# Gathering every edge's row from a joint table in three stages of a graph network kernel

## The edit

`src_x1`, `x2_rows` and `x3s_rows` become three parts of one table in DRAM, and `h2_src` and `h2s_rows` two parts of another. The index of an edge without a picked row now points to its own row in the first part instead of past the bound, so that every edge gathers one row. In the mean and convolution stages the gather writes to a new buffer `got`, and ScalarE scales it into `xs` behind the gather (scale 1 for picked rows); the loads of `a0r`, and in the output stage those of `f_xs`, are gone. ScalarE's place for that scaling within its program is another one too, and TensorE's turn waits for `x_ok`.

```diff
-        def local_put(V, which, aff, stage, b, s, aff_ok, staged):
-
-            t = b * (2 * TG) + s * TG
-            if which is not None:
-                V.tensor_copy(aff[s][:], local[which][:, bass.ds(t, TG), :]).then_inc(aff_ok, 1)
-            V.tensor_copy(stage[s][:], i_pick[:, bass.ds(t, TG)]).then_inc(staged, 1)
-
-        def local_rows(act, i, s, a0_in, aff_ok, x_ok, xs, a0r, aff):
-
-            act.wait_ge(a0_in[s], 16 * i + 16)
-            take(act, aff_ok)
+        def put_picks(V, index, stage, b, s, staged):
+
+            V.tensor_copy(stage[s][:], index[:, bass.ds(b * (2 * TG) + s * TG, TG)]).then_inc(staged, 1)
+
+        def scaled_rows(act, b, s, picked, x_ok, xs, got, which):
+
+            act.wait_ge(picked[s], 64 * b + 64)
             for j in range(TG):
-                last = nc.scalar.activation(xs[s][:, j, :], a0r[s][:, j, :], ACT.Identity,
-                                            bias=aff[s][:, j, 1:2], scale=aff[s][:, j, 0:1])
+                last = nc.scalar.activation(xs[s][:, j, :], got[s][:, j, :], ACT.Copy,
+                                            scale=local[which][:, bass.ds(b * (2 * TG) + (s * TG + j), 1)])
             last.then_inc(x_ok, 1)
...
(mean stage, GpSimd)
-                    bound = gp.to_reg(EP - 1)
-                    with gp.Fori(0, BODIES) as i:
+                    bound = gp.to_reg(2 * EP - 1)
+                    for s in range(2):
+                        take(gp, staged)
+                        picks(gp, bound, layer_rows[0:2 * EP], got, stage, picked, s)
+                    with gp.Fori(0, BODIES - 1) as i:
                         for s in range(2):
+                            gp.wait_ge(x_ok, 2 * i + (1 + s))
                             take(gp, staged)
-                            take(gp, x_ok)
-                            gp.nop().then_inc(a0_free, 1)
-                            picks(gp, bound, x2_rows, xs, stage, picked, s)
+                            picks(gp, bound, layer_rows[0:2 * EP], got, stage, picked, s)
(mean stage, ScalarE)
-                    for s in range(2):
-                        local_rows(act, 0, s, a0_in, aff_ok, x_ok, xs, a0r, aff)
 
                     def both(i, o, s, nxt, more):
-                        if more > 1:
-                            local_rows(act, i + (1 + o), nxt, a0_in, aff_ok, x_ok, xs, a0r, aff)
+                        if nxt is not None:
+                            scaled_rows(act, i + o, nxt, picked, x_ok, xs, got, 0)
                         take(act, var)
...
-                    skewed(act, (0, 1), lambda s: local_rows(act, 1, s, a0_in, aff_ok, x_ok, xs, a0r, aff), both,
-                           peel=2)
+                    skewed(act, (0, 1), lambda s: scaled_rows(act, 0, s, picked, x_ok, xs, got, 0), both, peel=2)
(mean stage, VectorE)
+                    def put_next(b, s):
+                        dve.wait_ge(picked[s], 64 * b + 64)
+                        put_picks(V, i_pick, stage, b + 1, s, staged)
...
                     def both(i, o, s, nxt, more):
-
+                        if more > 1:
+                            put_next(i + o, nxt)
                         take(dve, back)
(mean stage, TensorE)
                     def front(b, s):
-                        pe.wait_ge(picked[s], 64 * b + 64)
+                        pe.wait_ge(x_ok, 2 * b + (1 + s))
                         turn(b_s[s], xs[s]).then_inc(turned, 1)
(convolution stage, GpSimd and ScalarE)
-                    def pick(s):
+                    def pick(b, s):
+                        if not isinstance(b, int) or b:
+                            gp.wait_ge(x_ok, 2 * b + (s - 1))
                         take(gp, staged)
-                        take(gp, x_ok)
-                        gp.nop().then_inc(a0_free, 1)
-                        picks(gp, bound, x3s_rows, xs, stage, picked, s)
+                        picks(gp, bound, layer_rows, got, stage, picked, s)
...
                         nc.scalar.activation(xsT[s][:], b_s[:], ACT.Copy).then_inc(s_copied, 1)
                         if more:
-                            local_rows(act, b + 1, s, a0_in, aff_ok, x_ok, xs, a0r, aff)
+                            scaled_rows(act, b + s, 1 - s, picked, x_ok, xs, got, 1)
(output stage, SyncE, GpSimd and VectorE)
-                        if more > 1:
-                            take(sp, xs_free)
-                            load_h2(i + (1 + o), nxt)
...
-                    def pick(i, s):
-                        gp.wait_ge(h2_in[s], 16 * i + 16)
+                    def pick(b, s):
                         take(gp, staged)
-                        picks(gp, bound, h2s_rows, xs, stage, picked, s)
+                        if not isinstance(b, int) or b:
+                            take(gp, xs_free)
+                        picks(gp, bound, hidden_rows, xs, stage, picked, s)
...
                     def front(b, s, more):
+                        if more:
+                            dve.wait_ge(picked[s], 64 * b + 64)
+                            put_picks(V, i_pick, stage, b + 1, s, staged)
                         dve.wait_ge(d_in[s], 32 * b + 32)
                         take(dve, turned)
                         if more:
-                            local_put(V, None, None, stage, b + 1, s, None, staged)
                             V.nop().then_inc(xs_free, 1)
```

More of the change, by code:

```diff
@@ L127, in gnn_kernel @@
         dinv_row = dram("dinv_row", (1, EP))
-        src_x1 = dram("src_x1", (EP, D))
+        layer_rows = dram("layer_rows", (3 * EP, D))
+        src_x1, x2_rows, x3s_rows = [layer_rows[n * EP:(n + 1) * EP] for n in range(3)]
         e1_rows = dram("e1_rows", (EP + 1, D))
@@ L131, in gnn_kernel @@
         x1_rows = dram("x1_rows", (EP, D))
[L132 to L135, removed]
+        hidden_rows = dram("hidden_rows", (2 * EP, D))
+        h2_src, h2s_rows = hidden_rows[0:EP], hidden_rows[EP:2 * EP]
         z_rows = dram("z_rows", (EP, D))
@@ L167, in gnn_kernel @@
         i_pick = sb(main, "i_pick", [P, NT + 2 * TG], I32)
+        i_pick3 = sb(main, "i_pick3", [P, NT + 2 * TG], I32)
         i_srcout = sb(main, "i_srcout", [P, NT + 2 * TG], I32)
@@ L188, in gnn_kernel @@
         places_put = sem(main, "places_put")
-        local = [sb(main, f"local{n}", [P, NT, 2]) for n in range(2)]
+        local = [sb(main, f"local{n}", [P, NT]) for n in range(2)]
         dx = two(sb, main, "dx", [P, TG, D])
@@ L798, in _ @@
                     nc.gpsimd.iota(entry_i[:], pattern=[[P, NT]], base=1, channel_multiplier=1)
-                    for t in (i_src, i_dst, i_out, i_pick, i_srcout, k_add, k_out, k_dst, k_pick):
+                    for t in (i_src, i_dst, i_out, i_pick, i_pick3, i_srcout, k_add, k_out, k_dst, k_pick):
                         nc.gpsimd.memset(t[:, NT:NT + 2 * TG], 0)
@@ L1897, in gnn_kernel @@
         with Phase(nc) as st:
-            t1, t2, t3, t4, vv, ve = [sb(st, f"q_t{n}", [P, NT]) for n in range(6)]
+            t1, t2, t3, t4, t5, vv, ve = [sb(st, f"q_t{n}", [P, NT]) for n in range(7)]
             root = [sb(st, f"q_root{n}", [P, NT]) for n in range(2)]
@@ L1914, in _ @@
                     V.nop().then_inc(q_var, 1)
-                    ch.link(V.tensor_scalar(t4[:], t2[:], float(NONE + 1), None, ALU.mult))
+                    V.tensor_scalar(t5[:], t2[:], -1.0, 1.0, ALU.mult, ALU.add)
+                    ch.link(V.tensor_tensor(t4[:], t1[:], t2[:], ALU.mult))
+                    ch.link(V.scalar_tensor_tensor(out=t4[:], in0=t5[:], scalar=float(EP), in1=t4[:], op0=ALU.mult,
+                                                   op1=ALU.add))
                     V.scalar_tensor_tensor(out=i_pick[:, 0:NT], in0=place, scalar=-1.0, in1=t4[:],
+                                           op0=ALU.add, op1=ALU.add)
+                    ch.link(V.scalar_tensor_tensor(out=t4[:], in0=t5[:], scalar=float(EP), in1=t4[:], op0=ALU.mult,
+                                                   op1=ALU.add))
+                    V.scalar_tensor_tensor(out=i_pick3[:, 0:NT], in0=place, scalar=-1.0, in1=t4[:],
                                            op0=ALU.add, op1=ALU.add)
@@ L1921, in _ @@
                     V.tensor_tensor(i_srcout[:, 0:NT], t1[:], t3[:], ALU.add)
-                    for n in range(2):
-                        ch.link(V.memset(local[n][:, :, 1], 0.0))
                     take(dve, q_root)
                     for n in range(2):
-                        ch.link(V.reciprocal(local[n][:, :, 0], root[n][:]))
+                        ch.link(V.reciprocal(local[n][:], root[n][:]))
+                        ch.link(V.tensor_tensor(local[n][:], local[n][:], t2[:], ALU.mult))
+                        ch.link(V.tensor_tensor(local[n][:], local[n][:], t5[:], ALU.add))
                     ch.close()
@@ L1938, in gnn_kernel @@
         with Phase(nc) as st:
-            a0r, xs, x2r, y, outr = [two(sb, st, n, [P, TG, D]) for n in ("m_a0r", "m_xs", "m_x2r", "m_y", "m_outr")]
```

(95 more changed lines are left out.)

## The computation

```python
def _L2_gnn_ref(edge_feats, src, dst):
    msg = edge_feats[src]
    s = jax.ops.segment_sum(msg, dst, num_segments=n)
    cnt = jax.ops.segment_sum(jnp.ones((src.shape[0],), edge_feats.dtype), dst, num_segments=n)
    h_new = s / jnp.maximum(cnt, 1.0)[:, None]
    return ALPHA * edge_feats + (1.0 - ALPHA) * h_new
...
def gcn_conv(x, W, b, src, dst, n_nodes):
    loop = jnp.arange(n_nodes, dtype=src.dtype)
    s = jnp.concatenate([src, loop])
    d = jnp.concatenate([dst, loop])
    deg = jax.ops.segment_sum(jnp.ones(d.shape[0], x.dtype), d, num_segments=n_nodes)
    dinv = jnp.where(deg > 0, jax.lax.rsqrt(deg), 0.0)
    h = x @ W
    norm = (dinv[s] * dinv[d])[:, None]
    out = jax.ops.segment_sum(h[s] * norm, d, num_segments=n_nodes)
    return out + b
...
x = _layernorm(x + _L1_gnn_ref(...), axis=-1)
x = _layernorm(x + _L2_gnn_ref(x, src, dst), axis=-1)
x = _layernorm(x + _L3_gnn_ref(x, edge_index, ...), axis=-1)
```

## The kernel as it stood

| | |
|---|---|
| median of 3 runs | 5580.07 us (5574.4 to 5580.73) |
| the profiled execution: its own time, its span | 5586.38 us, 5584.7 us |
| busy: TensorE, VectorE, ScalarE, GpSimd | 49%, 65%, 40%, 57% of the span |
| mean stage, 4080 to 4441 us | 361 us; VectorE 213.04, ScalarE 180.78, GpSimd 199.05 us busy; granted clock 0.50 |
| convolution stage, 4441 to 5045 us | 604 us; TensorE 439.64, VectorE 412.98, ScalarE 363.02, GpSimd 413.41 us busy; granted clock 0.92 |
| output stage, 5045 to 5584 us | 539 us; VectorE 203.69, ScalarE 98.44, GpSimd 399.18 us busy; granted clock 0.50 |

### Profiler output for the unedited kernel

One profiled execution on the slowest core, in us unless ns is written; L12 is line 12 of the kernel. 1 busy time (PEld: TensorE's weight loads), 2 busy tenths in 40 slices (PEclk: granted clock), 3 DMA queues, 4 the chain that ended last, 5 costly groups with the idle time before them and its releaser, 6 DMA issues. The chain is left out here.

```text
span 5584.7 us, 70078 instructions
## 1 busy us (share of the span) xinstructions
PE 2764.2 (49%) x12793; PEld 1787.2 (32%) x12793; DVE 3626.3 (65%) x13358; ACT 2224.2 (40%) x4741; POOL 3174.6 (57%) x3076
## 2 busy tenths in 40 slices
PE   0000000177787876555537888888722277771111
PEld 0000000044455554333324444444422255551111
DVE  6767655366787886555546887888756577773343
ACT  0000000055565664333325666666555466661111
POOL 5666437555554554777764333433145467766776
PEclk9999999999999998777768898888855599995555
DMA  4565130022466887666644433434345456653332
GB/s 71 100 126 101 9 9 3 19 78 76 136 168 148 161 160 137 121 123 118 120 86 105 106 104 99 106 102 106 71 112 143 126 165 169 171 161 83 87 92 75
DMA packets 944538, 593.81 MB, mean 106 GB/s; under 512 B 195727, under 2 KB 864053, under 8 KB 944424
## 3 DMA queue, kind: packets, MB, share of 16 engines
q1 hardware_dynamic: 624778, 429.98, 26.8%
q0 software_dynamic: 118400, 109.99, 13.3%
q10 hardware_dynamic: 201296, 53.20, 6.2%
HBM read 416.97 MB, written 264.73 MB: 122 GB/s over the span
## 5 line engine op out<-in xcount | busy, mean ns | idle before, releaser
L1559 POOL DMA_INDIRECT b_rows<-node_ext,b_stage x400 | 409.8, 1025 | 641.8 <-POOLq L78 518.0
L1221 POOL DMA_INDIRECT h_rows<-e_rows,h_stage x400 | 408.7, 1022 | 245.4 <-issue 108.4
L344 PE MATMUL ps_dh<-dxT,w1s 128*128 128x512 f32 x784 | 450.5, 704 | 88.7 <-PEq L78 88.6
L353 PE MATMUL ps_do<-w2s,dh 128*128 128x128 f32 x3136 | 406.2, 283 | 0.0
L1237 POOL DMA_INDIRECT node_ext<-h_outr,h_stage_add x200 | 319.6, 1598 | 133.0 <-POOLq L78 81.8
L353 PEld LDWEIGHTS ps_do<-w2s,dh 128*128 128x128 f32 x3136 | 368.7, 193 | 48.0 <-issue 48.0
L331 ACT ACTIVATE dh<-ps_dh,b1s 128x512 f32<-128x512 f32 x392 | 268.2, 686 | 198.1 <-ACTq L78 197.4
L1475 POOL DMA_INDIRECT m_xs<-x_rows,m_stage x200 | 199.1, 995 | 258.8 <-POOLq L78 213.4
L320 ACT ACTIVATE dn<-dx,db,dr 128x128 f32<-128x128 f32 x784 | 322.4, 481 | 22.9 <-ACTq L78 22.3
L545 POOL DMA_INDIRECT rec_src<-rb_moved,rb_stage x200 | 198.4, 992 | 192.9 <-POOLq L78 135.1
L1221 POOL DMA_INDIRECT h_rows<-node_ext,h_stage x200 | 199.4, 997 | 158.7 <-POOLq L78 94.9
(11 more groups left out here) (401 smaller groups left out, 9087.6 us busy)
## 6 DMA issues: line engine op xcount, KB each, us to landing
dx<-in_x SPq DMA_DIRECT2D x196, 256.0 KB
out<-dy SPq DMA_DIRECT2D x196, 256.0 KB, 2.1
node_ext<-in_x ACTq DMA_DIRECT2D x50, 1000.0 KB, 8.4
e_rows<-h_outr SPq DMA_DIRECT2D x100, 256.0 KB
h_keep<-keep_src SPq DMA_DIRECT2D x150, 128.0 KB
h_e1r<-e_rows SPq DMA_DIRECT2D x50, 256.0 KB, 4.5
h_e2r<-e_rows SPq DMA_DIRECT2D x50, 256.0 KB, 5.4
src_x<-b_normal SPq DMA_DIRECT2D x50, 256.0 KB
```

Of the source, the lines that this page charges most:

```text
L344: nc.tensor.matmul(ps_dh[c][:], w1s[:, c * D:(c + 1) * D], dxT[s][:], start=True, stop=True)\
L353: last = nc.tensor.matmul(ps_do[:, j * P:(j + 1) * P], dh[s][:, c, j * P:(j + 1) * P], w2s[:, c, :], start=False, stop=(j == TG - 1 and c ...
L1221: gp.indirect_dma_start(rows[s][:, j, :], None, table, bass.IndirectOffsetOnAxis(ap=stage[s][:, j:j + 1], axis=0), bounds_check=bound, oob ...
L1559: gp.indirect_dma_start(rows[par][:, k, j, :], None, node_ext[0:N], bass.IndirectOffsetOnAxis(ap=stage[par][:, k, j:j + 1], axis=0), bound ...
```

## Measured

New time over old: 1.0278, so slower.

The changed kernel takes 5733.78 us (5728.96 to 5737.02) against 5579.59 us on the same chips: 1.0278 of the time before, 95% interval 1.026 to 1.0295. That is 154 us slower.

A forecast was written before the change was run, and what follows sets the result against it. The prediction took a closed ring through ScalarE's scaling to bound the mean stage, at 10.85 us a tile. Its sum was 5580 + 203 - 5 + 3, about 5780 us, range 5735 to 5810.

The forecast's parts named there:

- That the ring is closed, and that no gather lies on it: Mean stage: scaling waits on an earlier layernorm, closing a loop that hides GpSimd's gathers and their landing; slower 0.95.
- The size of the ring, 10.85 us a tile: Mean stage: scaling 1.65, turn to y 2.22, y to layernorm 5.34, layernorm to scaling 1.55, semaphore 0.1 us; 4.05 more.
- The other two terms: Mean stage: 2.22 us from the turn's start to y, and some 1.55 us from layernorm to the next scaling.
- 50 rounds at the full price: Mean stage: 4.05 us more a tile, counted over 50 tiles, some 203 us more.
- The output stage unchanged: Output stage: GpSimd's eight gathers and scatters, 1.3 us apart, set 10.4 us a tile, so 0 us change.
- The convolution stage 5 us faster: Convolution stage: scaling is a tile ahead of its turn; copies leaving VectorE's path save 5 us.
- 3 us for the step before the mean stage: The step ahead of the mean stage was to cost 3 us more.
- The rival that the prediction named: Mean stage: no closed loop; GpSimd's four gathers set 5.2 us a tile, 80 us less, 5500 us; faster had 0.03.

## Review

### Why the direction was right and the time was not

**The main cause.** In the mean stage the change made ScalarE scale the rows of tile k+1 only behind the layernorm of tile k-1, and directly ahead of what depends on it: the turn of k+1, behind which TensorE turns tile k back, y, scan, statistics and layernorm of tile k, and then the next scaling. That closed ring is 10.28 us a tile in the timeline, where the stage ran at 6.8 before, and the turns of that stage (TensorE's transposing of the gathered rows, 50 tiles) went from 333.5 to 499.5 us. With the scaling moved one tile further ahead, and all gathers and arithmetic kept, the kernel took 5522.87 us instead of 5733.78; with only TensorE's two turns exchanged it took 5634.64 us. The stage follows the ring: cut, it runs at 5.9 us a tile; with two steps out of it (8.29 us in the timeline), the turns take 403.9 us. The Trainium skill's page "PSUM — Partial Sum Buffer", section "Engine vs sequencer instructions", says that the queues of ScalarE, VectorE and GpSimd are strict first in, first out, and that matmuls run in program order; the exchanged turns, 99 us, and the moved scaling, 211 us, agree with that: an instruction that waits holds all behind it, ready or not.

**That the ring is closed, and that no gather lies on it:** right. The prediction gave 0.95 to slower on this. With the gathers cut back to the picked rows (30.4 MB less; the other edges' own rows are left out) the kernel took 5732.67 us, no difference, and ScalarE waited for a gather 11.1 us in all of the changed kernel's mean stage.

**The size of the ring, 10.85 us a tile:** this is the step that failed (its terms add up to 10.86), together with the count of rounds below. It took the scaling at the 1.65 us that four instructions with scale and bias columns took before, plus 0.1 us for the signal, for which no row stood; the new ones have no bias column (385 instead of 478 ns each, 1.26 us for four), the signal takes 0.05 us, and the turn starts 1.31 us after the scaling. It took y to layernorm at the old 5.34 us, with two copies between y and scan, of which the change drops one and moves the other off that stretch; it is 5.20 us. The other two terms, 2.22 us from turn to y and 1.55 us from layernorm to the next scaling, came out as forecast. Together 10.28 instead of 10.85 us, 0.57 us in each of 48 rounds, 27 us. With the bias column put back the kernel took 5757.03 us, 23 us more, the turns 17.9 us more, so the bias column's share (0.37 us a round) is shown by a run; the shares of the signal and of the copies are read from the traces alone. The diff showed the missing bias column and the moved copies. The Trainium skill's page "ScalarE: Activation LUTs", section "What ACT_TABLE_LOAD costs", says that each operand which is a pointer to a column adds about 93 ns to an activation; the two traces agree: 478 less 385 is 93 ns.

**50 rounds at the full price:** also too many, and a step that failed as well. The first two scalings have no layernorm between them, so the second turn comes 5.2 us behind the first, and the 49 intervals from first to last turn hold 48 full rounds: 48 times 10.28 and 5.2 make 498.7 us to the start of the last turn, and its last matmul starts 0.7 us later. The prediction multiplied by 50 both the new round and the old, and so took 203 us for what is 166. About 27 of these 37 us are the ring's size, the rest is this. They are the larger part of the 46 us between the forecast and the time; the small terms for the convolution stage and for the step before the mean stage, both of which came out lower than forecast, are the rest.

**The output stage unchanged:** right, its turns went from 501.2 to 499.2 us. GpSimd's eight instructions, each some 1.3 us behind the last, set it at 10.2 us a tile, and the load that was taken away had stood ahead of its need.

**The convolution stage 5 us faster:** the sign was right, the size half: its turns took 10.5 us less, and 6.7 to 10.6 us less over the profiles of the changed kernel and its four variants. In that stage ScalarE scales a tile ahead of the turn that needs it, so no ring arises; a copy of scales is gone from VectorE, and the copy of indices stands ahead of a wait rather than behind. From the addition that precedes the scan to the scan VectorE takes 0.61 instead of 0.75 us, 7 us in 50 tiles. That these copies make the 10.5 us is argued from the traces and not tried by a run; the shorter scaling there (1.27 instead of 1.65 us) is a rival that is not ruled out.

**3 us for the step before the mean stage:** not to be seen; the first turn of the mean stage came 0.6 us earlier than before. The first turn came between 4079.6 and 4088.9 us in the profiles of the changed kernel and its four variants, whose work ahead of it is nearly the same, so 3 us could not be seen either way.

**The rival that the prediction named**, an open ring and 5500 us, was not what this kernel does, but nearly what it does with the scaling a tile further ahead: 5522.87 us. So the change as a whole, with that one order mended, is 57 us faster than the kernel before, and the order that it came with cost 211 us.

### What to carry to other kernels

Where a step moves to another place in an engine's program, follow one item's signals through all engines until they come back to that step, and count each in-order engine's earlier instructions as links: where that ring is longer than what any engine needs for itself, its length, and not anyone's busy share, is the time of a tile, as the 10.28 us here. Scaling one tile further ahead costs no instruction but one signal, and was worth 4.3 us a tile here (turns of 499.5 against 287.9 us). When the ring is priced, price each instruction in its new form, with the operands that the diff gives it, and count the rounds at both ends.

### What the runs showed of the hardware

An indirect DMA's time on GpSimd did not depend on how many of its 128 rows it moved: 997 ns (median) with full gathers and with those that skip most rows, and 1.3 us from one to the next either way.

A packet in the records of these gathers is not a row. In 250 us of the mean stage (4150 to 4400 us) some 97 gathers of 128 rows left 3134 packets, about 32 a gather, or four rows each. With the gathers that skip most rows the count was the same, 3136, but the bytes fell from 6.43 to 1.34 MB and the packets' share of the 16 DMA engines from 9.1% to 2.5%. So the count of packets says nothing of the rows moved, and their time does shrink with the bytes. Over the whole kernel the count stayed at 118,400 and the share went from 14.8% to 13.1% only, since most of this queue's work lies in earlier stages. Filling the skipped places with useful rows thus added 1.7 points to a queue that was not the limit, and took away three loads of 256 KB a tile, one in each stage, from another (429.98 to 390.64 MB).
